# Two-layer residual graph kernel: adjacency casts regrouped between ScalarE's roots, fewer warming products, another order and split of the last output tiles

## The edit

ScalarE casts adjacency tile 3 directly after tile 2, ahead of root 0; behind root i it casts tile i+4 (behind root 3 tiles 7 and 8, behind roots 4 and 5 tiles 9 and 10). The warming products go from 90 to 72. The short output tile becomes third from last instead of last but one. The last output tile is computed as columns 0 to 320 and 320 to 512; its wait for an earlier normalization (`z_normed`) stands ahead of the last aggregate instead of ahead of the first part's addition. The final normalization and the last two stores stay in halves of 256 columns.

```diff
-CASTS_AFTER = {1: (3,), 2: (4,), 3: (5, 6), 4: (7, 8), 5: (9, 10)}
+CASTS_AFTER = {0: (4,), 1: (5,), 2: (6,), 3: (7, 8), 4: (9,), 5: (10,)}
-OUT_ORDER = (*range(T - 2), T - 1, T - 2)
+OUT_ORDER = (*range(T - 3), T - 1, T - 3, T - 2)
+LAST_PARTS = ((0, 320), (320, H))
             cast_adj(2)
+            cast_adj(3)
             for i in range(T):
                 act.wait_ge(moments_ready, i + 1)
...
             t = T - 1
             dve.wait_ge(out_stored[t % 4], 16 * (t // 4))
-            dve.wait_ge(z_normed, t - 1)
-            for half in range(2):
-                part = y4(t)[:, half * HALF:(half + 1) * HALF]
-                dve.wait_ge(out_done, T + half)
-                V.scalar_tensor_tensor(part, last_bank(half)[:, 0:HALF], 1.0 / WS, x_sb[:, OUT_ORDER[t], half * HALF:(half + 1) * HALF],
+            for n, (a, b) in enumerate(LAST_PARTS):
+                part = y4(t)[:, a:b]
+                dve.wait_ge(out_done, T + n)
+                V.scalar_tensor_tensor(part, last_bank(n)[:, 0:b - a], 1.0 / WS, x_sb[:, OUT_ORDER[t], a:b],
                                        ALU.mult, ALU.add).then_inc(z_ready, 1)
-                dve.wait_ge(z_ready, T + half)
-                ins = V.bn_stats(last_st[:, 6 * half:6 * half + 6], part)
-                if half == 0:
+                dve.wait_ge(z_ready, T + n)
+                ins = V.bn_stats(last_st[:, 6 * n:6 * n + 6], part)
+                if n == 0:
                     ins.then_inc(dve_step, 1)
                     steps += 1
                     finish_stats(T - 2)
             step(ins)
+            dve.wait_ge(z_normed, t - 1)
             V.bn_aggr(st[:, t % 2, 6:8], last_st[:, 0:12]).then_inc(z_moments, 1)
             finish_stats(t)
             dve.wait_ge(z_stats, T)
+            part = y4(t)[:, HALF:H]
             V.tensor_scalar(part, part, st[:, t % 2, 8:9], st[:, t % 2, 9:10], ALU.mult, ALU.add).then_inc(z_half_normed, 1)
...
-            keep_warm(90)
+            keep_warm(72)
...
-            for half in range(2):
-                transform(last_bank(half)[:, 0:HALF], T - 1, slice(half * HALF, (half + 1) * HALF))
+            for n, (a, b) in enumerate(LAST_PARTS):
+                transform(last_bank(n)[:, 0:b - a], T - 1, slice(a, b))
```

## What the kernel has to compute

```python
# x: 1354 x 512 f32; adj: 1354 x 1354, 0/1, about 0.3% ones and a full diagonal
def layer0(x, adj, pairs, Wq, bq, Wk, bk):      # 10,000 (sub, obj) pairs, 8 heads
    q = (x[sub] @ Wq.T + bq).reshape(-1, 8, 64)
    k = (x[obj] @ Wk.T + bk).reshape(-1, 8, 64)
    scores = zeros(8, n, n); scores[:, sub, obj] = ((q * k).sum(-1) / 8).T
    scores = where(adj == 0, -inf, scores); scores[:, i, i] = 1e-7
    return (softmax(scores, axis=2).sum(0) / 8) @ x
x = layernorm(x + layer0(x, adj, ...))
x = layernorm(x + (adj @ (x @ weight) + bias))
```

## Baseline

| what | value |
|---|---|
| median of 3 runs | 190.12 us |
| profiled execution | 190.65 us, its span 188.9 us, mean granted clock 0.98 |
| busy: TensorE / VectorE / ScalarE | 171.4 / 120.5 / 69.8 us |
| chain of waits, shares | PE 83%, DVE 9%, ACT 2%, issue 2% |
| adjacency tile 704 KB, median from issue to landing | 5.1 us |
| issue of the loads of tiles 3 to 5 | from 16.77 us |
| last two stores (128 KB each), issue to landing | 4.1 and 4.3 us |

### Profiler output for the unedited kernel

How to read it: one execution, slowest core, us unless ns; L and a number is a source line. 1 busy time by engine, 2 the same in 40 slices (tenths; PEclk the granted TensorE clock), 3 DMA queues, 4 the chain that set the end, 5 groups by cost and what they waited for, 6 DMA issues and landing times.

```text
span 188.9 us, 2880 instructions
## 1 busy us (share of the span) xinstructions
PE 171.4 (91%) x1044; PEld 93.6 (50%) x1044; DVE 120.5 (64%) x371; ACT 69.8 (37%) x121; POOL 65.1 (34%) x88
## 2 busy tenths in 40 slices
PE   3999956999999999999989999999998899999920
PEld 3955523446664444544434479545564344444610
DVE  3965889388999988774626710488982166565760
ACT  6677237567663332262111015124122013324250
POOL 5577777777777360038812520000000000000000
PEclk9999998899999999999999999999999999999995
DMA  5999989848749911110000610000000002131212
GB/s 143 380 371 229 392 295 263 255 121 334 207 107 337 355 61 56 41 20 0 1 0 3 178 63 5 0 2 0 0 3 3 7 2 95 72 116 56 111 63 80
DMA packets 13013, 22.80 MB, mean 121 GB/s; under 512 B 4361, under 2 KB 5804, under 8 KB 12864
## 3 DMA queue, kind: packets, MB, share of 16 engines
q1 hardware_dynamic: 7622, 18.32, 28.8%
q10 hardware_dynamic: 3338, 3.07, 5.0%
q0 software_dynamic: 2032, 1.16, 2.6%
HBM read 16.85 MB, written 5.68 MB: 119 GB/s over the span
## 4 chain that ended last, share of the span: by engine, by line
PE 83%; DVE 9%; ACT 2%; issue 2%; POOL 1%; DVEq 0%; ACTq 0%; POOLq 0%
PE acc L1190 21%; PE acc L1134 21%; PE acc L1282 11%; PE tr L1134 8%; PE tr L1115 4%; PE tr L1120 4%; PE tr L1236 4%; PE tr L1282 3%; PE acc L1290 2%; PE tr L1269 1%; DVE st L804 1%; PE tr L1148 1%; ACT adjT L625 1%; DVE xs L829 1%; PE tr L1254 1%
## 5 line engine op out<-in xcount | busy, mean ns | idle before, releaser
L1190 PE MATMUL acc<-adjT,x1s 128*128 128x512 f16 (+3 forms) x264 | 52.5, 354 | 0.0
L572 POOL DMA_INDIRECT ed_adj<-in_adj,ed_idx x44 | 44.1, 1001 | 15.6 <-issue 13.1
L1134 PE MATMUL acc<-xs,adjT 128*128 128x512 f16 (+1 forms) x176 | 42.0, 390 | 0.0
L1190 PEld LDWEIGHTS acc<-adjT,x1s 128*128 128x128 f16 (+1 forms) x264 | 25.0, 98 | 23.9 <-issue 1.4
L1134 PEld LDWEIGHTS acc<-xs,adjT 128*128 128x128 f16 (+1 forms) x176 | 17.3, 100 | 20.1 <-issue 2.3
L1282 PE MATMUL acc<-whl,xs 128*128 128x512 f16 (+1 forms) x108 | 23.5, 367 | 1.4 <-DVE xs L829 1.4
L1282 PEld LDWEIGHTS acc<-whl,xs 128*128 128x128 f16 x108 | 10.5, 98 | 13.1 <-DVE xs L829 1.7
L672 ACT ACTIVATE xs<-acc 128x512 f16<-128x512 f32 (+1 forms) x12 | 6.3, 541 | 29.0 <-PE acc L1190 29.0
L589 POOL DMA_INDIRECT found<-in_adj,top_i x8 | 9.9, 1238 | 15.5 <-DVE top_i L909 13.4
L1134 PE MATMUL tr<-xs,adjT 128*128 128x512 f16 (+1 forms) x66 | 15.1, 379 | 0.0
L829 DVE SCALAR_TENSOR_TENSOR xs<-acc,xs 128x512 f16<-128x512 f32 (+1 forms) x12 | 7.4, 624 | 10.7 <-ACT xs L672 10.6
(11 more groups left out here) (238 smaller groups left out, 214.7 us busy)
## 6 DMA issues: line engine op xcount, KB each, us to landing
stage<-in_adj_T SPq DMA_DIRECT2D x9, 704.0 KB, 5.1
x_sb<-in_x SPq DMA_DIRECT2D x3, 768.0 KB, 8.5
sums_dram<-y ACTq DMA_DIRECT2D x6, 256.0 KB, 4.3
sums_dram<-xd ACTq DMA_DIRECT2D x5, 256.0 KB, 4.5
out<-y SPq DMA_DIRECT2D x5, 256.0 KB, 2.0
stage<-in_adj_T SPq DMA_DIRECT2D x3, 384.0 KB, 6.9
hot<-row_dram SPq DMA_DIRECT2D x1, 1120.0 KB, 8.6
stage<-in_L_gnn_weight SPq DMA_DIRECT2D x1, 1024.0 KB, 5.3
```

Source lines behind the costliest of these rows:

```text
L572: nc.gpsimd.indirect_dma_start(out=ed_adj[0:EP, c:c + 1], out_offset=None, in_=adj_flat, in_offset=bass.IndirectOffsetOnAxis(ap=ed_idx[0:E ...
L1134: last = mm(sum_bank(i)[:, :], adjT[0:width[k], k, i * P:(i + 1) * P], xs[0:width[k], half, k, :], start=(k == 0 and half == 0), stop=(k = ...
L1190: ins = mm(mix_bank(u)[:, 0:j - i], x1s[0:width[k], half, k, f * P:(f + 1) * P], adjT[0:width[k], k, i:j], start=(k == 0 and half == 0), s ...
```

## Measured

Change in run time: -3.2%.

The changed kernel takes 184.16 us, the median of 5 runs (183.36 to 187.42), against 190.26 us before (5 runs, 188.87 to 191.77). The ratio is 0.9676, with a 95% interval of 0.9643 to 0.9708: faster by 3.2%, about 6.1 us.

A forecast was written before the change was run, and what follows sets the result against it. TensorE, busy for 91% of the span, was taken as the bound; 3.9 + 1.7 + 0.6 + 0.5 - 0.6 = 6.1 us off 190.1 gave 184.0 us, between 182.4 and 186.6.

The forecast's parts named there:

- The pause and the clock: Start of the fourth neighbour sum: TensorE's wait for the cast of tile 3 goes, 3.9 us; full clock after it, 1.7 us.
- What is given back on the way: Folds before words 7 and 8: ScalarE, waiting for tile 6's late load, delays them; 0.6 us taken off.
- The tail: Last output tile: VectorE starts its first part without the normalization wait; last aggregate about 0.6 us earlier, less 0.1 for a store.
- a loss of 0.1: End of the kernel: the last but one store grows from 148 to 256 KB, given 0.1 us.
- Fewer warming products: Start of the kernel: eighteen fewer products save 1.0 us, but tile 2's late cast leaves about 0.6 us.
- the 0.65 us over 11 products: Warming: the 11 word products that add 0.65 us, from which about 0.055 us per late, full-clock product was estimated.

## Afterwards

### Why the prediction came true in total, and where its terms were off

The forecast was 184.0 us within 182.4 to 186.6, and 184.16 us was measured. The kernel became 6.1 us faster mainly because TensorE no longer stands still for 3.86 us for the cast of tile 3 and the sum behind it takes 1.69 us less. This cause was named rightly and its terms held. Two other terms were too small by about 1 us each, one a loss and one a gain, and that they nearly cancelled is luck; a third had the wrong place.

**The pause and the clock (forecast 3.9 + 1.7 us): right.** TensorE stood still for 3.86 us before the fourth neighbour sum, because ScalarE cast adjacency tile 3 only behind its second root. With the casts regrouped, tile 3 ahead of the first root, and nothing else changed, that sum started at 26.61 instead of 30.87 us and took 4.91 instead of 6.60 us. That the 1.69 us belonged to the pause was shown apart: with 60 products whose result nobody uses put into the pause and the cast left late, the sum still started at 30.99 us but took 4.91 us, and the kernel took 188.75 instead of 190.54 us. By the Trainium skill (TensorE: Matmul & The Clock Gate, part 1) the array's clock is 1.2 or 2.4 GHz by how busy it has lately been; this trace agrees, with a mean granted clock of 0.69 behind the pause and 1.00 without it.

**What is given back on the way (forecast 0.6 us, through a ScalarE that waits for tile 6): the step that failed, in size and in cause.** The forecast had ScalarE held by the late load of tile 6, and VectorE's folds late behind it. The casts alone brought the kernel from 190.54 to 186.80 us, by the medians 3.7 us (by the ratio 1.6 to 4.9) and not the forecast 5.0. In their trace one wait is new: 1.69 us for the table, VectorE's f16 copy of the folded words, at the first product that looks pairs up in it. Before, VectorE had 3.7 us of idle time in that stretch (2.83 and 0.87 us, waiting for sums) and had copied the table 0.3 us ahead of the first look; with the 5.55 us of the pause and the slow sum gone it had none and had become the limit. Its share of the chain that ended last rose from 9% to 26%. Tile 6 was not the reason: with its load issued first, ScalarE waited no longer for it and TensorE still waited 1.45 us for the table. The order of VectorE's queue was: with the table's copy moved ahead of one scale and shift and one split, the wait fell to 0.16 us, VectorE's share of the chain to 8%, and the kernel took 182.85 us. The forecast mechanism showed in small in the trace of the whole change with 90 warming products (tile 6 held ScalarE for 2.33 us, VectorE stood idle for 0.32 us behind it), and in full only in the changed kernel's profiled execution of 187.42 us: there tile 6 held ScalarE for 4.27 us, VectorE stood idle for 2.24 us behind it, and the wait for the table grew to 2.40 us with a granted clock of 0.64 after it.

**The tail (forecast 0.6 - 0.1 = 0.5 us): mis-sized.** The new order of the last tiles, the split at column 320 and the moved wait for an earlier normalization alone took the kernel from 190.54 to 188.92 us (by the ratio 0.5 to 1.9 us). In the traces 0.8 us lie ahead of the last store's issue, a little over the 0.6 of the forecast. Another 0.65 us lie behind it, where the forecast had a loss of 0.1: it went by the bytes of the store ahead of the last two (148 KB before, 256 KB after). The last two stores landed 3.5 and 3.6 us after their issue, not 4.1 and 4.3. The short tile's store has 74 rows; while it runs alone the DMA engines' busy share is 0.13, about 2 of 16, at 41 GB/s, where a full tile's store has 1.00 and 393 GB/s. The Trainium skill (DMA: Bandwidth & Descriptors, section on why a DMA increments its semaphore by 16) has the number of engines as the largest one up to 16 that divides the slowest dimension of both sides, here the rows. By that, 74 rows use 2 engines and 128 rows 16; this trace agrees. That the order alone, and not the split, brought the 0.65 us was not tried.

**Fewer warming products (forecast 0.6 us): size about right, place wrong.** With 90 put back the whole change took 184.73 instead of 184.16 us, which the runs do not separate from noise. The forecast had the whole term at the start. There the trace of before allowed 0.46 us at most with the cast of tile 2 where it was (it ended at 20.33 us, and TensorE began that tile's words at 20.79), and the 0.65 us over 11 products that it went by are 0.059 us each, not 0.055. Only 0.14 us showed, between the whole change with 90 products (tile 2's words at 20.60 us) and the one with 72 and tile 6's load first (20.46 us): the warming products sped up later in the second trace, with 12 of them between 6.8 and 7.8 us against 19. The rest is in the pause before the first output tile, 1.44 and 0.76 us in the same two traces.

So, by the traces of the experiments: 5.55 us from the pause and its clock, less about 1.6 us for the table, plus about 1.45 us at the tail and 0.8 us with the warming products, is 6.2 us; measured were 6.1. These are readings of single traces, and the runs hold each of the smaller ones only to about 1 us.

### What to carry to other kernels

When the limiting engine is moved up by several microseconds, add up the idle time of every engine that must keep pace with it over the same stretch: what exceeds that idle time can come back as a new wait, even when every transfer lands in time. Here 5.55 us met 3.7 us of idle time, and 1.45 to 1.69 us came back. Put the result that the limiting engine wants next at the head of the helper's queue, ahead of work wanted later. Just ahead of the last stores keep no store that runs on few DMA engines, as the one with 74 rows did, and count a pause of TensorE together with the slow products behind it.

### What the runs showed of the hardware

- A pause of TensorE of 3.80 or 3.86 us was followed by a granted clock of 0.62 to 0.69; pauses of 1.45 to 1.69 us were followed by full clock, and one of 2.40 us, in the changed kernel's profiled execution of 187.42 us, by 0.64. That last pair was seen once.
- Ahead of the first output tile TensorE passes a branch over code that is not run. In five kernels with 90 warming products (one of them with 60 more later on) it pauses there for 1.36 to 1.52 us, which the profile lays on VectorE's last split. In three kernels with 72 it starts at once, although that split is not done, and pauses 0.31 to 0.78 us after six products. So VectorE was not what it waited for. The Trainium skill (Runtime: NRT & Kernel Launch, section Instruction fetch mechanics) says that code comes in blocks of 256 instructions and that a taken branch out of the fetched blocks stalls. A stall that shifts with the count of earlier instructions fits that, though 60 more products left the pause at 1.42 us; no run isolated it.
- With TensorE starting at 2.84 or 2.85 us each time, the warming products sped up at another time from run to run: in the stretch from 6.8 to 7.8 us 22 are counted in one trace and 12 in four, with the granted clock listed as 1.00 in all of them, so seventy-two products can take as long (7.00 us) as ninety (6.98 us).
